# Two attentions and eight routed experts on one core: a new order of steps, and the cells' experts packed into two integers

## The diff under test

The list of steps is another one. The experts of a batch's 15 cells are no longer loaded as 15 values for each use; VectorE sums them into two integers of eight digits of three bits, each engine loads these two, and works out a cell's offset by shifts and masks in its registers, one cell ahead of its use. The four small arrays of offsets and their VectorE instructions are gone; GpSimd writes the digits' factors once.

The list, from the last `pv` of the attention on (its earlier part is drawn anew too and is left out here):

```diff
-    pv:44 oc:14 oT:14 loadx:0 osT:3 proj:3 ln:5 regs:0 stage:0-2 xT:0-1 e1:0-2 hat:5 hT:5 stage:3 e2:0-1 e1:3
-    router:1 stage:4-5 e2:2 gates:1 e1:4 stage:6 e1:5 stage:7 e2:3-4 stage:8 place:1 est:0 e1:6 est:1-2 e1:7 est:3
-    e2:5 stage:9 e1:8 b2:0 stage:10 e2:6 regs:1 est:4 e2:7 e1:9-10 scat:1 e2:8 stage:11-12 est:5 e2:9 e1:11 e2:10
-    est:6 e1:12 e2:11 stage:13 e1:13 est:7 stage:14 e2:12 loadx:1 xT:2 stage:15 est:8 e1:14 est:9 xT:3 e2:13-14
...
-    est:15 e1:19 e2:18 e1:20 e2:19 stage:21-22 egat:0 stage:23 e1:21 stage:24 e1:22 stage:25 e2:20 e1:23 est:16
-    e2:21 stage:26 est:17 e1:24 est:18 e2:22 est:19 e2:23 est:20 e1:25 e2:24 store:0 e1:26 est:21-22 e2:25 stage:27
-    e1:27 e2:26 est:23 stage:28 est:24-26 e1:28 e2:27 stage:29 e1:29 e2:28 est:27-28 e2:29 gT:1 est:29 b2:1 egat:1
-    store:1
+    scores:77 scores:83 regs:0 scores:82 stage:0-1 oc:12 oT:13 pv:41 scores:84 pv:40 scat:0 oT:15 pv:44-45 oc:14
+    loadx:0 oT:12 oT:14 osT:3 proj:3 xT:0-1 e1:0-1 ln:5 load_fc:5 hT:5 e1:2 hat:5 stage:2 est:0 e2:0 router:1
+    gates:1 stage:3-4 e2:1 e1:3 est:1 e1:4 place:1 scat:1 stage:5-6 e1:5 stage:7 e2:2 stage:8 e2:3 est:2 stage:9
+    est:3 e2:4 est:4 e1:6 regs:1 est:5-7 e1:7 e2:5 e1:8 est:8 gT:0 e2:6 e1:9 est:9 e2:7 stage:10 est:10 e2:8 est:11
+    stage:11-12 est:12-13 e1:10-11 e2:9 b2:0 e1:12 est:14 e2:10 e1:13 e2:11-12 stage:13 xT:2 est:15 e2:13 xT:3
+    loadx:1 e1:14 est:16 e1:15-16 e2:14 stage:14 e2:15 e1:17 stage:15-16 e2:16 e1:18 e2:17 e1:19 est:17-18 stage:17
...
+    e2:23 e1:25 stage:24 e2:24 est:20 gT:1 e1:26 e2:25 est:21 stage:25 e1:27 stage:26 e2:26 stage:27 e1:28 e2:27
+    e1:29 e2:28-29 stage:28 est:22 stage:29 egat:0 est:23-27 b2:1 est:28 egat:1 est:29 store:0-1
```

The registers (TensorE's part; SyncE and ScalarE take theirs from the same function):

```diff
-        def load_values(engine, values, largest):
+        def load_words(engine, b):
             _, loaded = nc.values_load_multi_w_load_instructions(
-                values, engines=(engine,), min_val=0, max_val=largest,
+                experts_at[0:1, b], engines=(engine,), min_val=0, max_val=(1 << BITS * DIGITS) - 1,
...
+        def expert_times(words, i, bits):
+            word, shift = words[i // DIGITS], BITS * (i % DIGITS) - bits
+            if shift >= 0:
+                return (word >> shift) & (E - 1 << bits)
+            return (word & (E - 1 << BITS * (i % DIGITS))) * (1 << -shift)
...
-                    nc.vector.tensor_copy(expert_at[:, n], cell_expert[0:1, :])
-                    nc.vector.tensor_scalar(weight_at[:, n], cell_expert[0:1, :], float(P * FC), None, ALU.mult)
-                    nc.vector.scalar_tensor_tensor(out=tile_at[:, n], ...)
-                    nc.vector.tensor_scalar(bias_at[:, n], ...).then_inc(cells_ready, 1)
+                    link(nc.vector.tensor_tensor(digit_part[:, :, :],
+                                                 cell_expert[0:1, :].rearrange("p (w i) -> p w i", w=WORDS),
+                                                 digit[:, :, :], ALU.mult))
+                        nc.vector.tensor_reduce(experts_at[:, n], digit_part[:, :, :], AX.X, ALU.add) \
+                            .then_inc(cells_ready, 1)
...
+            def find_tile(n):
+                b, i = n // CELLS, n % CELLS
+                tile_from[n] = nc.tensor.compute_val(nc.s_assert_within(
+                    i * P - expert_times(words_of[b], i, P_BITS), 0, P * TILES, ...))
...
                 elif kind == "regs":
                     pe.wait_ge(cells_ready, n + 1)
-                    weights_of[n] = load_values(mybir.EngineType.PE, weight_at[0:1, n], P * FC * (E - 1))
-                    tiles_of[n] = load_values(mybir.EngineType.PE, tile_at[0:1, n], P * TILES)
+                    words_of[n] = load_words(mybir.EngineType.PE, n)
+                    find_tile(n * CELLS)
...
                 elif kind == "e1":
...
+                    weights_from[n] = nc.tensor.compute_val(expert_times(words_of[b], i, FF_BITS))
+                    if i < CELLS - 1:
+                        find_tile(n + 1)
```

More of the change, by code:

```diff
@@ L54 @@
 CELLS = TILES + E - 1
+DIGITS = 8
+WORDS = 2
+BITS = 3
+FF_BITS, P_BITS, FC_BITS = FF.bit_length() - 1, P.bit_length() - 1, FC.bit_length() - 1
 ROW = D + 2
@@ L64 @@
 ORDER_OF_STEPS = """
[L65 to L84, removed]
@@ L85 @@
-    scores:81 max:93 scores:79 neg:12 max:95 hT:4 max:92 max:90 mT:12 max:89 router:0 neg:15 max:88 max:91 mT:15
-    gates:0 neg:14 scores:80 pv:43 scores:76 pv:42 mT:14 oc:13 scores:87 scores:86 scores:85 place:0 pv:47
-    scores:77-78 pv:46 oc:15 gT:0 scores:82 pv:40 oT:13 pv:41 oc:12 scores:84 oT:15 scores:83 scat:0 pv:45 oT:12
-    pv:44 oc:14 oT:14 loadx:0 osT:3 proj:3 ln:5 regs:0 stage:0-2 xT:0-1 e1:0-2 hat:5 hT:5 stage:3 e2:0-1 e1:3
-    router:1 stage:4-5 e2:2 gates:1 e1:4 stage:6 e1:5 stage:7 e2:3-4 stage:8 place:1 est:0 e1:6 est:1-2 e1:7 est:3
@@ L90 @@
-    e2:5 stage:9 e1:8 b2:0 stage:10 e2:6 regs:1 est:4 e2:7 e1:9-10 scat:1 e2:8 stage:11-12 est:5 e2:9 e1:11 e2:10
-    est:6 e1:12 e2:11 stage:13 e1:13 est:7 stage:14 e2:12 loadx:1 xT:2 stage:15 est:8 e1:14 est:9 xT:3 e2:13-14
-    e1:15 stage:16 est:10 stage:17 est:11-12 e1:16 est:13 stage:18 est:14 e1:17 e2:15-16 stage:19-20 e1:18 e2:17
-    est:15 e1:19 e2:18 e1:20 e2:19 stage:21-22 egat:0 stage:23 e1:21 stage:24 e1:22 stage:25 e2:20 e1:23 est:16
-    e2:21 stage:26 est:17 e1:24 est:18 e2:22 est:19 e2:23 est:20 e1:25 e2:24 store:0 e1:26 est:21-22 e2:25 stage:27
@@ L95 @@
-    e1:27 e2:26 est:23 stage:28 est:24-26 e1:28 e2:27 stage:29 e1:29 e2:28 est:27-28 e2:29 gT:1 est:29 b2:1 egat:1
-    store:1
+    warm:6 ln:0 hat:0 hT:0 ln:1 ctx_ln:0 hat:1 clear:1 qk0:0-1 v:0 max:0 max:7 hT:1 clear:0 max:1 k:1 max:4-5 qk0:2
+    max:2 max:6 max:3 v:1 qk0:3 max:9 mT:0 max:22 clear:2 max:12 neg:0 neg:2 neg:1 q:1 scores:5 scores:4 max:23
+    scores:6 max:20 max:19 max:17 max:16 neg:3 pv:2 scores:7 max:14 load_fc:4 max:21 scores:3 max:18 scores:2 max:13
+    pv:3 scores:0 mT:2 max:11 scores:1 max:10 max:57 pv:0 max:15 scores:19 max:8 max:28 scores:17 pv:1 mT:1 max:47
@@ new lines @@
+    scores:20 oc:0 max:29 scores:21 max:31 max:27 max:60 scores:18 pv:10 scores:22 scores:16 ctx_hat:0 max:26 max:59
+    oT:0 pv:9 clear:3 scores:14 pv:8 scores:13 max:25 scores:23 ctx_T:0 max:40 neg:7 max:24 scores:9 pv:11 max:30
+    scores:8 max:62 scores:10 max:58 mT:3 kc_diag:0 oc:2 scores:15 max:56 max:46 ctx_k:0 scores:11 pv:4 scores:12
+    max:61 pv:7 scores:27 max:45 pv:6 max:37 scores:26 pv:5 oc:1 scores:28 oT:2 max:63 scores:24 ctx_vA:0 scores:25
+    neg:5 pv:13 max:44 max:53 mT:7 scores:29 pv:12 scores:31 oT:1 scores:30 max:39 pv:14 max:35 scores:62 max:43
@@ new lines @@
+    oc:3 pv:15 scores:61 max:41 oT:3 scores:63 max:42 scores:58 max:36 osT:0 scores:59 max:32 pv:31 mT:5 max:34
+    scores:57 max:38 proj:0 scores:56 ln:2 scores:60 load_fc:0 pv:29 scores:40 max:33 scores:44 scores:41 hat:2
+    pv:28 scores:45 max:54 hT:2 neg:4 max:52 scores:46 load_fc:3 pv:30 mT:4 oc:7 max:51 scores:43 max:48 neg:6 q:2
+    pv:20 scores:47 scores:39 max:49 pv:22 scores:42 max:55 oT:7 scores:35 scores:38 pv:23 scores:34 pv:21 oc:5
+    max:50 scores:36 scores:32 pv:19 mT:6 scores:37 oT:5 scores:33 max:74 pv:17 max:72 load_fc:6 scores:54-55 pv:16
@@ new lines @@
+    max:64 ctx_vB:0 scores:53 oc:4 pv:18 max:67 scores:49 max:75 scores:48 oT:4 max:66 scores:52 pv:27 neg:10
+    scores:51 max:73 scores:50 pv:24 max:65 load_fc:2 pv:26 max:69 max:78 max:71 load_fc:1 mT:10 pv:25 max:77 oc:6
+    mT:8 oT:6 neg:8 max:70 max:79 osT:1 scores:72 max:68 proj:1 scores:71 max:76 neg:9 scores:70 pv:37 mT:9 neg:11
+    scores:65 mT:11 scores:64 oc:10 ln:3 hat:3 pv:36 scores:66 hT:3 pv:33 q:3 scores:75 oc:8 pv:32 scores:67
+    scores:69 oT:10 scores:68 scores:74 scores:73 oT:8 oc:9 oc:11 pv:35 pv:34 oT:9 pv:38-39 oT:11 max:83 max:86
@@ new lines @@
+    osT:2 neg:13 max:84-85 max:87 proj:2 max:81 mT:13 ln:4 max:80 max:93 max:92 hat:4 max:95 scores:79 load_fc:7
+    max:89 hT:4 neg:12 max:82 neg:15 max:88 max:94 router:0 max:91 gates:0 mT:12 scores:81 mT:15 scores:80 max:90
+    pv:43 place:0 scores:78 mT:14 scores:86 pv:42 scores:87 oc:13 neg:14 scores:85 scores:76 pv:47 pv:46 oc:15
+    scores:77 scores:83 regs:0 scores:82 stage:0-1 oc:12 oT:13 pv:41 scores:84 pv:40 scat:0 oT:15 pv:44-45 oc:14
+    loadx:0 oT:12 oT:14 osT:3 proj:3 xT:0-1 e1:0-1 ln:5 load_fc:5 hT:5 e1:2 hat:5 stage:2 est:0 e2:0 router:1
@@ new lines @@
+    gates:1 stage:3-4 e2:1 e1:3 est:1 e1:4 place:1 scat:1 stage:5-6 e1:5 stage:7 e2:2 stage:8 e2:3 est:2 stage:9
+    est:3 e2:4 est:4 e1:6 regs:1 est:5-7 e1:7 e2:5 e1:8 est:8 gT:0 e2:6 e1:9 est:9 e2:7 stage:10 est:10 e2:8 est:11
+    stage:11-12 est:12-13 e1:10-11 e2:9 b2:0 e1:12 est:14 e2:10 e1:13 e2:11-12 stage:13 xT:2 est:15 e2:13 xT:3
+    loadx:1 e1:14 est:16 e1:15-16 e2:14 stage:14 e2:15 e1:17 stage:15-16 e2:16 e1:18 e2:17 e1:19 est:17-18 stage:17
+    e2:18 e1:20 stage:18-19 e2:19 e1:21 e2:20 e1:22 stage:20-21 e2:21 stage:22 e1:23 est:19 e2:22 e1:24 stage:23
@@ L280, in build @@
         cell_part = sb("cell_part", [P, CELLS, E])
```

(66 more changed lines are left out.)

## The program it belongs to

```python
# x (2, 512, 128), ctx (2, 154, 128); 16 heads of 8; 8 experts, 2 per row, 512 hidden units
q = _ln(latents, ...);        x = latents + _mha(q, q, ...)
qc = _ln(x, ...); kv = _ln(tokens, ...);  x = x + _mha(qc, kv, ...)
h = _ln(x, ln_g, ln_b)
logits = h @ rw.T + rb
vals, idx = jax.lax.top_k(logits, 2)
gates = jax.nn.softmax(vals, axis=-1)
h1 = gelu(einsum('nd,efd->enf', hf, fc1_w) + fc1_b)          # for the chosen experts only, in the kernel
eo = einsum('enf,edf->end', h1, fc2_w) + fc2_b
x = x + sum over the 2 picks of gate * eo[pick]
```

## Where the time went without the edit

| | us |
|---|---|
| time, median of three runs | 287.6 |
| profiled execution, span | 288.3 |
| TensorE busy (PE) | 244.1 (85%) |
| VectorE busy (DVE) | 170.5 (59%) |
| ScalarE busy (ACT) | 157.0 (54%) |
| GpSimd busy (POOL) | 88.4 (31%) |

### Profiler output for the unedited kernel

One profiled execution on the slowest core, in us unless ns is written; L12 is line 12 of the kernel. 1 busy time (PEld: TensorE's weight loads), 2 busy tenths in 40 slices (PEclk: granted clock), 3 DMA queues, 4 the chain that ended last, 5 costly groups with the idle time before them and its releaser, 6 DMA issues.

```text
span 288.3 us, 4931 instructions
## 1 busy us (share of the span) xinstructions
PE 244.1 (85%) x1486; PEld 137.3 (48%) x1486; DVE 170.5 (59%) x373; ACT 157.0 (54%) x279; POOL 88.4 (31%) x138
## 2 busy tenths in 40 slices
PE   7877897999999899999797699985798388998960
PEld 2433323234335323335233363243798287998950
DVE  3899979899999966669514975324327212314123
ACT  1443526568878869873773135641677134755520
POOL 2631028032002550003300200571034765253640
PEclk9999557799999979999999755596599779999995
DMA  7013040010200024101222000016144437467513
GB/s 245 19 30 79 24 106 24 0 41 3 58 12 3 5 73 103 48 2 42 78 55 57 2 2 6 29 46 183 37 131 139 129 109 228 128 190 240 163 36 109
DMA packets 17897, 21.73 MB, mean 75 GB/s; under 512 B 2869, under 2 KB 10481, under 8 KB 17873
## 3 DMA queue, kind: packets, MB, share of 16 engines
q1 hardware_dynamic: 16113, 17.96, 21.7%
q0 software_dynamic: 1472, 3.03, 3.0%
q10 hardware_dynamic: 288, 0.43, 0.5%
HBM read 13.98 MB, written 3.56 MB: 61 GB/s over the span
## 4 chain that ended last, share of the span: by engine, by line
PE 56%; DVE 19%; issue 7%; DMA 7%; ACT 6%; SPq 3%; POOL 2%; DVEq 0%; ACTq 0%; POOLq 0%
PE ps_o L1074 10%; DVE row_max L772 8%; PE ps_r L1146 8%; PE ps_r L1054 7%; PE ps_r L1160 6%; PE ps_x L934 4%; PE ps_r L1014 4%; DVE row_max L776 3%; SPq L392 2%; PE ps_r L1025 2%; PE ps_o L1086 2%; PE ps_o L1081 2%; PE ps_r L964 2%; ACT probs L637 2%; PE ps_r L921 2%
## 5 line engine op out<-in xcount | busy, mean ns | idle before, releaser
L637 ACT ACTIVATE probs<-ps_r 128x1024 f32<-128x1024 f32 (+1 forms) x88 | 84.2, 985 | 35.7 <-PE ps_r L1054 29.6
L772 DVE TENSOR_REDUCE row_max<-ps_r 128x2 f32<-128x1024 f32 x64 | 75.3, 1221 | 9.8 <-PE ps_r L1014 8.9
L671 ACT ACTIVATE hidden<-ps_r,cols_sb 128x128 f32<-128x128 f32 x120 | 33.8, 375 | 28.0 <-PE ps_r L1146 28.0
L559 POOL DMA_INDIRECT expert_rows<-k_part,to x30 | 28.9, 965 | 36.9 <-DVEq L900 34.2
L543 POOL CAST max_part<-row_max 128x16 fp32r<-128x16 f32 x16 | 3.2, 200 | 116.6 <-issue 77.7
L1160 PE MATMUL ps_r<-fc_sb,hidden 128*128 x240 | 32.3, 282 | 6.5 <-issue 5.6
L1074 PE MATMUL ps_o<-probs,v_aug 128*9 128x512 f32 x256 | 37.0, 652 | 0.0
L898 DVE COPY k_part<-ps_r 128x128 f32<-128x128 f32 x30 | 8.7, 291 | 46.6 <-PE ps_r L1160 46.6
L1146 PE MATMUL ps_r<-xT,fc_stage 128*128 x240 | 34.1, 295 | 2.0 <-issue 1.0
L1014 PE MATMUL ps_r<-k_tile,q_tile 32*128 32x512 f32 x128 | 33.6, 538 | 2.3 <-DVE k_tile L736 1.0
L1054 PE MATMUL ps_r<-q_tile,k_tile 32*128 32x512 f32 x128 | 32.4, 530 | 3.7 <-DVE row_max L772 2.2
(11 more groups left out here) (172 smaller groups left out, 277.7 us busy)
## 6 DMA issues: line engine op xcount, KB each, us to landing
fc_stage<-fc_w SPq DMA_DIRECT2D x30, 256.0 KB, 3.4
q_tile<-q_part SPq DMA_DIRECT2D x36, 64.0 KB, 2.1
fc_sb<-fc_w SPq DMA_DIRECT2D x8, 256.0 KB, 2.9
hidden<-sorted_rows SPq DMA_DIRECT2D x2, 520.0 KB, 4.5
q_part<-expert_rows SPq DMA_DIRECT2D x4, 256.0 KB, 3.6
k_tile<-k_part SPq DMA_DIRECT2D x12, 64.0 KB, 2.1
x_sb<-x SPq DMA_DIRECT2D x2, 256.0 KB, 4.4
fc_sb<-w_rep SPq DMA_DIRECT2D x1, 512.0 KB, 5.5
```

The source lines that it names most:

```text
L559: nc.gpsimd.indirect_dma_start(expert_rows[b], bass.IndirectOffsetOnAxis(ap=to[:, b, i:i + 1], axis=0), e_out[:, n % OUT_BUFS], None).then ...
L637: nc.scalar.activation(probs[:, i:i + w], ps_r[:, slot("s", r), 0:w], ACT.Exp, scale=SCALE).then_inc(s_read, 1)
L671: ins = nc.scalar.activation(hidden[:, n % HIDDEN, c * P:c * P + P], ps_r[:, slot("s", r), c // 2, c % 2 * P:c % 2 * P + P], ACT.Gelu, bia ...
L772: nc.vector.tensor_reduce(heads[:, 2 * pair:2 * pair + 2, t], ps_r[:, slot("m", r)], AX.X, ALU.max).then_inc(m_read, 1)
```

## Timing with the edit

The edit cost 3.5% of the run time.

The change made the kernel slower: 297.4 us (median of four executions, 295.2 to 298.7) against 287.0 us (286.2 to 287.9) for the kernel before, a ratio of 1.035 with a 95% interval of 1.029 to 1.042. The forecast was 282.0 us, range 274 to 290.

A forecast was written before the change was run, and what follows sets the result against it. TensorE was taken to set the time in the expert stage, with gains where it stands still. Sum: 287.6 - 5.2 - 1.5 - 1 + 1.5 + 0.5 = 281.9 us; predicted 282.0 us, range 274 to 290.

The forecast's parts named there:

- The attention's new order: Attention steps: same work in a new order, could move either way with TensorE's clock; taken as 0 us.
- The second load of registers: Expert stage: two packed words replace 30 values, cutting TensorE's 5.62 us late product to some 0.4 us; 5.2 us saved.
- The sorted rows' earlier scatter: Expert cells: second batch scattered before cell 5, not around cell 9, removing most of a 1 to 2 us stall; 1.5 us saved.
- The faster clock in the cells: Ten us from 220 us: TensorE idle 4.2 us at clock 0.88; a faster clock may give back 1 us.
- The register arithmetic: TensorE's queue: some six register instructions per cell, 9 us over 30 cells if none hidden; 1.5 us charged.
- The first store behind the second gather: Kernel's tail: the first store now stands behind the 3.04 us second gather; about 0.5 us lost.
- The strongest way to the other side: Bare register work between products costs 9 us, attention's lower clock 2 us: about 293 us; slower by over 0.5%: 0.19.

The follow-up runs named there:

- the packing alone: The change with the old list of steps, so only the experts' packing is left, against the kernel before: 283.8 us, ratio 0.986 (0.980 to 0.992).

## Looking back

### Why the prediction was wrong

The main cause: up to the first output projection the new order of steps leaves TensorE at its lower clock, 1.2 of 2.4 GHz, for most of the time from 25 to 89 us, and that stage takes 111.4 us instead of 92.7. Of these 18.7 us, 16.3 are longer busy time of TensorE for nearly the same number of matmuls (381 recorded instead of 378 from 15 us on), and 2.4 are idle time. What follows the stage is 10.2 us faster than before (185.4 against 195.6). With the old order put back up to the first projection only, the kernel took 284.5 us instead of 297.4; with the new order kept and 52 extra products, whose results nobody reads, put into TensorE's pauses, the clock in 25 to 75 us rose from 0.57 and 0.61 to 1.00 and 0.96, and the kernel took 287.8 us, although it had more work. The first projection came at 100.7 instead of 111.4 us, so 10.7 of the 18.7 us went when the clock rose, and the extra products' own time, about 11 us by an estimate from their lengths, is still in what is left.

- **"The attention's new order has the same work, and I take 0."** This is the step that failed. The work is the same, the 1,486 matmuls are the same, but they took 12.1 us more of busy time (256.2 against 244.1 us), since more of them ran at the lower clock. The forecast looked at the clock at 175 to 200 us, behind the part that decided, and not at 29 to 58 us, where the page before already showed a clock of 0.5 to 0.7.
- **The second load of registers, 5.2 us off the path.** Right: of the 5.6 us pause 0.26 us are left. That with the packing alone the cells' products took 5.1 us less (66.5 instead of 71.6) is near the forecast by luck: there the wait for the sorted rows grew by 2.6 us, and about 2 us came from a higher clock and smaller waits.
- **The sorted rows' earlier scatter, 1.5 us.** Right in kind, in the full change: TensorE's waits in the cells no longer name that load. With the packing alone in the old order the wait grows from 1.43 to 3.99 us: the pause ahead of it had hidden a part, and a stall removed is partly paid at the next one.
- **The faster clock in the cells, 1 us.** Right in kind: TensorE was busy 61.1 us there instead of 62.7, at a clock of 0.96 instead of 0.91. Together with the two points above 7.7 us were forecast for the cells, and 8.7 us came.
- **The register arithmetic, 1.5 us lost, and 9 us in the worst case.** Wrong in size: nothing. A cell's two products still take 0.89 us each, back to back, and TensorE is busy 9.98 us of the ten from 250 to 260 us.
- **The first store behind the second gather, 0.5 us lost.** It cost nothing: from the cell product that stands last in the chain to the end it is 12.3 us in both.
- **The strongest way to the other side, 293 us.** It named a lower clock in the attention, but as 2 us beside 9 us of bare register work. The clock alone was the larger thing.

How the order brings the clock down, as far as the traces show it: row maxima stand one behind the other in it, and each keeps VectorE for 1.2 us. From 21 to 24 us TensorE waited 0.63 us for a maximum and 0.81 us for VectorE's split of the keys, and was busy 1.51 us of 3 (2.65 before); at 25 us its clock fell, 5 us earlier than before. It came back near 28 us, TensorE waited 1.34 us for VectorE's next split of the keys, and the clock fell again near 32 us and stayed low to 59 us. Then TensorE waited 1.18 and 0.40 us for row maxima, and it fell once more near 62 us; with ten extra products in those two pauses the first projection came at 104.9 instead of 111.4 us. The Trainium skill, page "TensorE: Matmul & The Clock Gate", section "A second HAM failure mode: psum-queue depth-cycling", says that short idle times between groups of products, while PSUM buffers are cycled, can make the clock swing between its levels; this case's traces agree on the idle times, with a clock of 0.57 and 0.61 in the change and 1.00 and 0.96 with the pauses filled; that the cycling of PSUM buffers has a part in it, no run here shows.

What stays open is what the new order would take if the clock stayed up without the extra products. With them the first projection is 8.0 us later than before, at a higher clock; TensorE is busy 10.9 us longer up to there, about their own time, but they stand in pauses, some of which are the new order's own waits.

### What to carry to other kernels

Before a new order of steps is judged by the waits that it takes away, look where the granted clock of TensorE is already low in the profile before: an order that spaces its products a little worse there can keep the clock low for tens of microseconds, and this cost more here (18.7 us) than all the gains behind it brought (10.2 us). Busy share does not show it; the count of matmuls per stretch and the clock beside it do. And where a change has two halves, price them apart: here the packing alone was worth about 4 us, and the order drawn with it cost nearly 14 us (283.8 to 297.4).

### What the runs showed of the hardware

- More work made the kernel faster: 52 products whose results nobody reads took 9.6 us off the time (297.4 to 287.8 us), since the clock stayed up (1.00 instead of 0.57 from 25 to 50 us). 33 of them at other places won nothing (299.8 us), and the clock fell at 36 us, among them.
- The clock fell at 25 us without any long pause before it: the longest wait shown for TensorE between 16 and 25 us is 0.81 us, and it was busy 1.51 us of the 3 us from 21 to 24 us.
- Once low, the clock did not come back at the first busy stretch: in the change TensorE was busy all of the 8.5 us from 81 to 89.5 us, at a clock of 0.50 throughout.
- The same steps do not always get the same clock: three kernels have the same list of steps up to the first projection (the kernel before, the packing alone, the old order up to that projection), and their clocks from 69 to 72 us were 1.00, 1.00 and 0.64.
